# Rounding and value evictions moved from VectorE to ScalarE, with the value biases added by TensorE

### What does this kernel compute?

```python
Q = relu(x @ Wq + bq); K = relu(x @ Wk + bk); V = relu(x @ Wv + bv)
scores = einsum('bqhd,bkhd->bhqk', Qh, Kh) / sqrt(dh)      # key mask, causal mask, softmax
out = einsum('bhqk,bkhd->bqhd', attn, Vh) + x              # then a second layer norm
logits = xf @ router_w.T + experts_bias                    # of the expert phase
```

### Which lines change?

ScalarE, no longer VectorE, rounds the second part of each of the four query and key tiles of a sequence (at steps 12, 14, 19 and 22, before at 11, 13, 17 and 23). It also takes each value block from PSUM with the relu and copies the logits from PSUM. TensorE adds the biases of both with one more matmul per block, of 64 rows, of which two carry the rounded bias and what the rounding left, times ones; these rows are made once at the start. The values go straight into `v_aug`, of which there are three in place of two, and the tile `vtmp` and the relu over it are gone.

```diff
@@ -89,7 +89,7 @@
         cmask = sb("cmask", [P, 2, P], BF16)
         half = sb("half", [P, NT])
         zeros = sb("zeros", [P, rows_dram.shape[2] * C // P])
-        gamma_b, beta_b, bv_b = sb("gamma_b", [P, C]), sb("beta_b", [P, C]), sb("bv_b", [P, C])
+        gamma_b, beta_b = sb("gamma_b", [P, C]), sb("beta_b", [P, C])
         rbias_b = sb("rbias_b", [P, E])
         one = sb("one", [1, 1])
         bcol = sb("bcol", [P, 2 * NC])
@@ -113,15 +113,17 @@
         xhl = sb("xhl", [P, 2, NC, S], R32)
         qf, r1 = sb("qf", [P, 2 * NC, S]), sb("r1", [P, 2 * NC, S])
         parts = sb("parts", [P, 3, 2 * NC, S], BF16)
-        vtmp = sb("vtmp", [P, NT, C])
+
+        ones_rows, bias_rows = sb("ones_rows", [64, P], R32), sb("bias_rows", [64, C + E], R32)
         q_aug = [sb(f"q_aug{i}", [P, H, S], BF16) for i in range(2)]
         k_aug = [sb(f"k_aug{i}", [P, H, S], BF16) for i in range(2)]
-        v_aug = [sb(f"v_aug{i}", [P, NT, H, 32]) for i in range(2)]
+        v_aug = [sb(f"v_aug{i}", [P, NT, H, 32]) for i in range(3)]
         mx = sb("mx", [P, NT, H])
         nm = sb("nm", [P, 2, NT, 2, HH], BF16)
         negT = sb("negT", [2 * HH, 2, S], BF16)
         pT = sb("pT", [P, 2, GH, S])
+        bv_b = pT[:, 0, 0, 0:C]
         oTs = sb("oTs", [P, 2, S])
         rsum = sb("rsum", [P, NT, GH])
         y = sb("y", [P, NT, C])
...
@@ -181,14 +183,13 @@
         AT_V = (26, 27, 31, 32)
         AT_COPY = (14, 24, 34, 0)
         AT_NEG_OUT = (24, 1)
-        AT_RELU = 4
+        AT_V_ACT = (26, 28, 31, 33)
         AT_OUT_SQUARE = 12
         AT_SQUARE = 9
         AT_NORMALISE = (23, 29, 40, 5)
         AT_OUT = (9, 10, 13, 15, 16)
         AT_X_LOW = (5, 8)
-        AT_SECOND = (11, 13, 17, 23)
-        AT_V_OUT = (26, 28, 31, 33)
+        AT_SECOND = (12, 14, 19, 22)
         AT_NORM = (1, 2, 3, 14, 15, 18, 20, 24, 26, 41, 42)
         K_BANK, V_BANK, O_BANK = (1, 0, 0, 1), (0, 1, 1, 0), (0, 0, 1, 0)
@@ -443,6 +444,18 @@
                 fn(parts[:, 0, u], misc[K_BANK[k]][:], ACT.Relu, bias=bcol[:, u:u + 1], scale=scale)
                 fn(qf[:, u], misc[K_BANK[k]][:], ACT.Relu, bias=bcol[:, u:u + 1], scale=scale).then_inc(qf_ready, 1)
+            def second_part(b, k):
+                await_(act, r1_done, 2 * NC * b + k + 1)
+                u = TILE_ORDER[k]
+                fn(parts[:, 1, u], r1[:, u], ACT.Copy).then_inc(b1_done, 1)
+
+            def values_relu(b, q):
+                await_(act, v_ps, NT * b + q + 1)
+                await_(act, pv_done, NPV * (b - 2))
+                bank = misc[V_BANK[q]]
+                fn(v_aug[b % 3][:, q, :, 0:D], bank[:, 0:C].rearrange("p (h d) -> p h d", h=H), ACT.Relu)
+                fn(logits[:, b, q], bank[:, C:C + E], ACT.Copy).then_inc(vaug_done, 1)
+
             await_(act, bcol_ok, 1)
             def body(i, par, tail, attend, maxima, project, norm):
@@ -453,15 +466,14 @@
                         copy_out(i - 1, 3)
                     if s == AT_NEG_OUT[1] and attend:
                         copy_neg(i, 1)
-                    if s == AT_RELU and maxima:
-                        await_(act, v_out, NT * (i + 2))
-                        await_(act, pv_done, NPV * i)
-                        fn(v_aug[1 - par][:, :, :, 0:D], vtmp[:].rearrange("p t (h d) -> p t h d", h=H),
-                           ACT.Relu).then_inc(vaug_done, 1)
+                    if s in AT_V_ACT and project:
+                        values_relu(i + 2, AT_V_ACT.index(s))
                     if s in AT_X and project:
                         x_high(i + 2, AT_X.index(s))
                     if s in AT_K and project:
                         tile_out(i + 2, AT_K.index(s))
+                    if s in AT_SECOND and project:
+                        second_part(i + 2, AT_SECOND.index(s))
                     if s == AT_OUT_SQUARE and tail:
                         await_(act, a2_ready, i)
                         for q in range(NT):
@@ -490,14 +502,15 @@
             vec = nc.vector
             _, setup_mark, setup, _ = chain(dve, setup_sem, 0)
-            vec.memset(v_aug[0][:, :, :, D + 1:32], 0.0)
-            vec.memset(v_aug[1][:, :, :, D + 1:32], 0.0)
-            vec.memset(v_aug[0][:, :, :, D:D + 1], 1.0)
-            vec.memset(v_aug[1][:, :, :, D:D + 1], 1.0)
+            for k in range(3):
+                vec.memset(v_aug[k][:, :, :, D + 1:32], 0.0)
+                vec.memset(v_aug[k][:, :, :, D:D + 1], 1.0)
+            setup_mark(vec.memset(bias_rows[:].bitcast(F32), 0.0))
             vec.memset(zeros[:], 0.0)
             await_(dve, consts, 7)
             vec.tensor_copy(identb[:], identf[:])
             vec.tensor_copy(cmask[:], cmaskf[:]).then_inc(consts_dve, 1)
+            setup_mark(vec.memset(ones_rows[:].bitcast(F32), 1.0))
             await_(dve, w_in, 48)
             wst = qf[:].rearrange("p a (c n) -> p a c n", c=NC)
             for a in range(2):
@@ -510,6 +523,12 @@
             setup(vec.tensor_copy(wv[0][:, :, 0:C], wst[:, 2]))
             setup(vec.tensor_tensor(wv[1][:, :, 0:C], wst[:, 2], wv[0][:, :, 0:C].bitcast(F32), ALU.subtract))
             await_(dve, rows_in, 16 * 7)
+            for values, part in ((bv_b, slice(0, C)), (rbias_b, slice(C, C + E))):
+                rounded = xhl[0:64, 0, 0, part]
+                setup(vec.tensor_copy(rounded, values[0:64]))
+                vec.tensor_copy(bias_rows[0:1, part], values[0:1])
+                setup(vec.tensor_tensor(bias_rows[32:33, part], values[32:33], rounded[32:33].bitcast(F32),
+                                        ALU.subtract))
             for a in range(2):
                 vec.tensor_copy(browp[:, C * a:C * (a + 1)].rearrange("o (t d h) -> o t d h", t=NC, h=HT),
                                 brow[:, C * a:C * (a + 1)].rearrange("o (t h d) -> o t d h", t=NC, h=HT)
@@ -621,19 +640,6 @@
                 await_(dve, xh_done, NC * b + c + 1)
                 vec.tensor_tensor(xhl[:, 1, c], misc[1 - c][:], xhl[:, 0, c].bitcast(F32), ALU.subtract
                                   ).then_inc(xl_done, 1)
-
-            def second_part(b, k):
-                await_(dve, r1_done, 2 * NC * b + k + 1)
-                u = TILE_ORDER[k]
-                vec.tensor_copy(parts[:, 1, u], r1[:, u]).then_inc(b1_done, 1)
-
-            def values_out(b, q):
-                await_(dve, v_ps, NT * b + q + 1)
-                if q == 0:
-                    await_(dve, vaug_done, b)
-                bank = misc[V_BANK[q]]
-                vec.tensor_tensor(vtmp[:, q], bank[:, 0:C], bv_b[:], ALU.add)
-                vec.tensor_tensor(logits[:, b, q], bank[:, C:C + E], rbias_b[:], ALU.add).then_inc(v_out, 1)
             def row_maximum(b, u):
                 q, h, heads, keys = s_units[u]
@@ -718,10 +724,6 @@
                     if project:
                         if s in AT_X_LOW:
                             x_low(i + 2, AT_X_LOW.index(s))
-                        if s in AT_SECOND:
-                            second_part(i + 2, AT_SECOND.index(s))
-                        if s in AT_V_OUT:
-                            values_out(i + 2, AT_V_OUT.index(s))
                     if maxima and s in (NU2 - 1, NU - 1):
                         minus_maxima(i + 1, s // NU2)
                     if attend:
@@ -798,8 +800,9 @@
             def values(b, q):
                 for c in range(NC):
-                    last = three(misc[V_BANK[q]][:, 0:C + E], [xhl[:, a, c, P * q:P * (q + 1)] for a in range(2)],
-                                 [w[:, c] for w in wv], c == 0, c == NC - 1)
+                    three(misc[V_BANK[q]][:, 0:C + E], [xhl[:, a, c, P * q:P * (q + 1)] for a in range(2)],
+                          [w[:, c] for w in wv], c == 0, False)
+                last = mm(misc[V_BANK[q]][:, 0:C + E], ones_rows[:], bias_rows[:], start=False, stop=True)
                 last.then_inc(v_ps, 1)
             def mask_rows(b):
@@ -843,12 +846,12 @@
             def weigh(b, par, g, j):
                 if (g, j) == (0, 0):
-                    await_(pe, vaug_done, b + 1)
+                    await_(pe, vaug_done, NT * (b + 1))
                 await_(pe, exp_done, NU * b + last_unit[g, j] + 1)
                 if j == 0:
                     await_(pe, ot_copied, GROUPS * b + g - 1)
                 for n in range(GH):
-                    last = mm(oT[g % 2][32 * n:32 * (n + 1), P * j:S], v_aug[par][:, j, GH * g + n],
+                    last = mm(oT[g % 2][32 * n:32 * (n + 1), P * j:S], v_aug[b % 3][:, j, GH * g + n],
                               pT[:, j % 2, n, 0:S - P * j], start=j == 0, stop=j == NT - 1,
                               tile_position=(0, 32 * n), skip_group_check=True)
                 last.then_inc(pv_done, 1)
@@ -867,17 +870,17 @@
                         if tail:
                             await_(pe, o_normed, GROUPS * i - 1)
                         else:
-                            await_(pe, v_out, NT * (i + 2) - 1)
```

(17 more changed lines are left out.)

### What did one profiled run look like?

The page is one execution under the profiler, slowest core; times in us unless marked ns, Lnnn a source line. Parts: engine busy times, 40 slices in busy tenths (PEclk is TensorE's granted clock), DMA queues, the critical chain, the costliest instruction groups (busy, mean ns, idle before and its releaser), DMA issues.

```text
span 2393.6 us, 36846 instructions
## 1 busy us (share of the span) xinstructions
PE 1946.5 (81%) x13172; PEld 1403.8 (59%) x13172; DVE 1433.8 (60%) x3064; ACT 1009.3 (42%) x1935; POOL 1092.5 (46%) x880
## 2 busy tenths in 40 slices
PE   0478888888888898899156769999999999994776
PEld 0245455544444454554045558888888888883665
DVE  6578888888888888875512234444444444442554
ACT  0225555555555555566111124445445455441221
POOL 4434545544455444532365533444444444445553
PEclk9779989999999999999578789999999999996888
DMA  1766666677666666661344514444454454433453
GB/s 53 144 121 129 118 143 137 136 148 136 138 137 127 132 141 132 110 137 55 101 165 147 174 55 150 140 152 146 140 161 139 140 165 140 141 113 114 144 161 109
DMA packets 219930, 315.50 MB, mean 132 GB/s; under 512 B 18891, under 2 KB 180309, under 8 KB 213589
## 3 DMA queue, kind: packets, MB, share of 16 engines
q1 hardware_dynamic: 207508, 280.21, 47.1%
q0 software_dynamic: 12288, 33.57, 4.3%
HBM read 204.62 MB, written 109.08 MB: 131 GB/s over the span
## 4 chain that ended last, share of the span: by engine, by line
PE 38%; another core or an unknown queue 5%; issue 4%; DVE 2%; ACT 1%; DMA 1%; POOL 0%; DVEq 0%; SPq 0%; POOLq 0%
PE gu L1500 23%; PE yp L1516 13%; PE xt L1489 2%; DVE hf L1392 0%; ACT sil L1278 0%; DMA xr<-expert_rows 0%; ACT hid_h L1280 0%; POOL expert_rows L1235 0%; DVE acc L1448 0%; DVE sil L1349 0%; DVE acc L1409 0%; DVE sil L1350 0%; DVE hid_l L1394 0%; POOL w_dn_l L1227 0%
## 5 line engine op out<-in xcount | busy, mean ns | idle before, releaser
L1500 PE MATMUL gu<-xc,w_up_h 128*128 128x512 f32 x1760 | 573.4, 407 | 107.5 <-DVE hf L1392 45.6
L419 ACT ACTIVATE pT<-st_ps 128x512 f32<-128x512 f32 (+1 forms) x704 | 384.9, 557 | 446.9 <-PE st_ps L840 400.1
L641 DVE TENSOR_REDUCE mx<-s_ps 128x1 f32<-128x512 f32 (+3 forms) x704 | 437.0, 637 | 98.6 <-PE s_ps L819 82.0
L1500 PEld LDWEIGHTS gu<-xc,w_up_h 128*128 128x128 f32 x1760 | 335.4, 196 | 197.3 <-issue 106.3
L817 PE MATMUL s_ps<-k_aug,q_aug 97*128 97x512 bf16 (+3 forms) x1024 | 297.4, 323 | 137.5 <-DVE mx L641 131.3
L1227 POOL TENSOR_TENSOR w_up_l<-w_raw,w_up_h 128x512 fp32r<-128x512 f32 x164 | 210.2, 1304 | 426.2 <-ACT w_up_h L1273 426.2
L1278 ACT ACTIVATE sil<-gu 128x512 f32<-128x512 f32 x220 | 129.6, 589 | 551.1 <-PE gu L1500 371.4
L1500 PE MATMUL gu<-xc,w_up_l 128*128 128x512 f32 x880 | 354.6, 403 | 3.9 <-issue 3.6
L1392 DVE TENSOR_TENSOR hf<-sil,gu 128x512 f32<-128x512 f32 x220 | 151.2, 687 | 305.7 <-ACT sil L1278 249.1
L1516 PE MATMUL yp<-w_dn_h,hid_h 128*128 128x256 f32 x880 | 258.6, 294 | 49.5 <-issue 31.7
L838 PE MATMUL st_ps<-q_aug,k_aug 99*128 99x512 bf16 (+3 forms) x1024 | 288.3, 314 | 12.4 <-ACT pT L419 11.8
(11 more groups left out here) (195 smaller groups left out, 3263.5 us busy)
## 6 DMA issues: line engine op xcount, KB each, us to landing
w_raw<-in_L_ffn_w_dram SPq DMA_DIRECT2D x117, 512.0 KB, 5.3
part_scr<-parts SPq DMA_DIRECT2D x64, 384.0 KB, 4.1
q_aug<-part_scr SPq DMA_DIRECT2D x192, 128.0 KB
k_aug<-part_scr SPq DMA_DIRECT2D x192, 128.0 KB
expert_rows<-zeros SPq DMA_DIRECT2D x32, 640.0 KB, 5.2
xr<-expert_rows SPq DMA_DIRECT2D x39, 512.0 KB
expert_results<-yo SPq DMA_DIRECT2D x39, 512.0 KB, 3.3
x_sb<-in_L_attn_x_dram SPq DMA_DIRECT2D x16, 512.0 KB, 6.6
```

Source lines behind the costliest of these rows:

```text
L419: fn(pT[:, j % 2, h:h + heads, 0:w], unit_view(st_ps[u % 2], heads, w), ACT.Exp).then_inc(exp_done, 1)
L641: vec.tensor_reduce(mx[:, q, h:h + heads], unit_view(s_ps[u % 2], heads, keys), AX_X, ALU.max).then_inc(s_max, 2)
L1500: last = mm(gu[m % 2][:, a], w_up[wpar][x][:, a, c, P * m:P * (m + 1)], xc[par][:, y, c], start=k == 0, stop=k == 3 * NC - 1)
```

### How fast was the old version?

| | before |
|---|---|
| median of 3 runs (lowest to highest) | 2385.97 us (2380.54 to 2399.36) |
| the profiled execution: time, span | 2395.51 us, 2393.6 us |
| granted TensorE clock, mean over the span | 0.912 |
| busy over the span: PE, DVE, ACT, POOL | 1946.5, 1433.8, 1009.3, 1092.5 us |
| busy in the stretch 600 to 700 us: PE, DVE, ACT, POOL | 84.8, 83.8, 57.0, 46.9 us |
| granted clock in that stretch | 0.97 |
| start of the same step of two iterations on VectorE | 650.07 and 715.38 us |

### What was predicted before the run?

VectorE and TensorE were taken to bound the attention phase by turns. About 3.4 us won, less TensorE and ScalarE costs, netted about 2.5 us in some 15 iterations, 38 us: forecast 2348 us, between 2308 and 2384.

### Faster or slower?

New time over old: 1.0084, so slower.

The changed kernel takes 2404.03 us (median of 11 runs, 2398.81 to 2422.32) against 2385.41 us of the kernel before beside it: slower by 0.8%, ratio 1.0084, 95% interval 1.0057 to 1.0112. 2348 us was forecast, and the forecast range ended at 2384 us.

What follows compares the result with a forecast made beforehand.

Steps and rivals of the forecast that it cites:

- the long cast: One VectorE cast per iteration, 2.18 us, in the attention phase, said to lie where VectorE is the limit.
- the first two value blocks: VectorE's work on these blocks and their logits, 0.41 and 0.15 us each, said to lie where VectorE is the limit.
- A lighter VectorE wins TensorE's idle time of 7.7 us per iteration: Steady attention phase: TensorE's plain scores idle for VectorE's maxima, 7.7 us of each 65.3 us iteration, winnable by lightening VectorE.
- the two casts in them: VectorE's 2.18 us cast and its last cast per iteration, both said to lie where VectorE is the limit; counted 2.6 us.
- Four more matmuls of 0.28 us, half of it paid: TensorE per iteration: four added matmuls, 1.1 us together, half of it where VectorE waits for TensorE.
- ScalarE's first rounding holds up the squares by 0.4 to 0.6 us: Per iteration, the rounding comes ahead of squares for which VectorE already waited 2.00 us; that much is lost.
- The rest of ScalarE's new work falls into its idle time: Four roundings of at most 0.68 us and four value blocks, less one relu: most said to fill ScalarE's idle time.
- The strongest way to a slower kernel: If 4 us of added ScalarE work all delayed the exponentials, iterations grow about 2 us, to some 2415 us.

### Why was the prediction wrong?

The main cause of the slower kernel is the four bias matmuls per sequence on TensorE, in the one stretch of the iteration where TensorE was already the limit. Without them, the rest of the change unaltered, the kernel took 2378.7 us in place of 2404.0: they cost 25 us, more than the whole loss of 19 us.

The larger part of the distance to the forecast is a win that did not come. Without the bias matmuls the kernel was only some 6 us faster than before, where the forecast, leaving out its charge for them, has about 46 us. In terms of one iteration: the long cast was counted with 2.18 us and gave about 0.4; the first two value blocks were counted with 1.1 us and gave nothing; the matmuls were charged with 0.57 us and took 1.64. The three make about 4.0 us, which accounts for the distance between the 2.5 us forecast as won and the 1.46 us lost. Point by point:

- *A lighter VectorE wins TensorE's idle time of 7.7 us per iteration: the wait is real, but little of the work was taken from where it lies.* TensorE's waits for VectorE's maxima lie in the first 26 of 44 steps, about 6 us per iteration, and in the last three, about 1.8 us; in steps 26 to 41, in which the values are taken, there were none, and TensorE was busy for 15.33 of 15.40 us before the change. The prediction counted the first two value blocks as won there. They were not: even without the bias matmuls that stretch took 16.29 us in place of 15.50, and with the whole change VectorE only waits longer for scores, 80.2 us in place of 40.4 us within 600 us. The step failed because it looked at whether VectorE itself stood beside a wait. Whether the other engine waits, in that very stretch, was the question to ask. (The pieces that the prediction names add up to 3.7 us rather than its 3.4; that changes nothing here.)
- *The long cast of 2.18 us is won in full: wrong.* It was a wait beside GpSimd. With GpSimd's addition beside it cut to a few columns, and nothing done to the cast, the cast took 1.16 us; the other casts of the same shape take 0.42 us. With the cast gone the wait passed on: the next three operations on four elements a partition took 0.31, 1.08 and 0.17 us behind the cast, now take 1.1 us each, and end within 0.02 us of three GpSimd operations; the stretch as a whole became 0.38 us shorter, the same with only the rounding moved. The Trainium skill, page "SBUF — State Buffer", section "SBUF: two separate sides", says of the port pair that VectorE and GpSimd share that it is an exclusive lock, held for a whole instruction. The trace agrees, with those three pairs of ends. In all, the first 26 steps became 0.87 us shorter, where the prediction counted 2.6 us for the two casts in them.
- *Four more matmuls of 0.28 us, half of it paid: mis-sized threefold.* One put 0.41 us between its neighbours, and all of it was paid: 1.64 us per iteration, not 0.57. The 0.28 us was not a price at all; matmuls of that length follow each other every 0.12 us. What made this one dear is its 64 rows among matmuls of 128: padded with zeros to 128 rows it cost 0.12 us in the trace. The Trainium skill, page "TensorEngine Tiling (Array Packing)", lists 64 rows as a row-tiling mode under "Available Configurations" and says under "Key Properties" that a change of mode drains TensorE. The 0.21 us ahead of it and 0.32 us behind it, where 0.12 us is usual, fit that; that a drain is what they are, no run here shows. The share of the shape in the lost time is less certain: the padded kernel took 2395.1 us, 9 us less, where the starts give 64 x 0.29 = 19 us, and the intervals overlap. In the one profiled execution of each, the attention phase ended 11.3 us sooner with the padded matmuls and 21.0 us sooner without any.
- *ScalarE's first rounding holds up the squares by 0.4 to 0.6 us: right.* VectorE's median wait for them was 2.00 us wherever VectorE rounds and 2.52 us wherever ScalarE does, with the values moved or not.
- *The rest of ScalarE's new work falls into its idle time: not quite.* With the rounding alone moved the kernel took 2369.1 us; with the values moved as well, but no bias matmul, 2378.7 us. So even free of its matmuls the second half of the change loses some 10 us (7 us by the end of the attention phase in the profiled executions). About 1.6 us of it is the longer setup (VectorE reaches its first layer norm at 26.2 in place of 24.6 us). For the rest the trace of the changed kernel shows ScalarE taking the last value block and its logits ahead of the copy that TensorE's next transposes wait for, with one exponential between them:

```profile
675.68 0.38 ACT L456 ACTIVATE v_aug<-misc 128x256 f32<-128x256 f32 x1
675.94 0.18 ACT L457 ACTIVATE logits<-misc 128x8 f32<-128x8 f32 x1
...
676.48 0.63 ACT L425 ACTIVATE oTs<-oT 128x512 f32<-128x512 f32 x1
...
676.68 0.38 PE L841 MATMUL st_ps<-q_aug,k_aug 99*128 99x512 bf16 x1
...
677.25 0.52 PE L862 MATMUL misc<-identf,oTs 128*128 128x128 f32 x3
```

  The transposes start 0.57 us after the last column scores, 0.28 us in the kernel before. It is 0.56 or 0.57 us in each of nine iterations without the bias matmuls too, and 0.27 or 0.28 us in each with only the rounding moved: 0.29 us per iteration, some 4.6 us over 16 by an estimate from these starts. No run put the copy ahead of the value block, so that this is the cause of the loss is not shown, and a few us stay open.
- *The strongest way to a slower kernel, added ScalarE work delaying the exponentials: not what happened.* The kernel with only the rounding moved to ScalarE was faster by 0.7%, and the whole change lost through TensorE. That this way's 2415 us came nearer to 2404 than the forecast did is luck: the time went elsewhere.

### What carries over to other kernels?

Before work is taken off an engine, look in that very stretch at who waits: if the other engine is busy from end to end there, as TensorE was here, little can be won, and what is put on that engine is likely to be paid in full. Price a matmul by the distance between the starts of its neighbours, and keep it in the shape of its neighbours. An instruction that is long only once in an iteration may be waiting inside its own span; here taking it out handed the wait to the next ones.

### What did the runs show of the hardware?

- A 64-row float32r matmul of 264 columns among 128-row ones took 0.41 us of TensorE's sequence, the same matmul with 128 rows 0.12 us, both at a granted clock of 1.00.
- Three VectorE operations on four elements a partition, of a kind that takes about 0.16 us where GpSimd has nothing to do, lasted 1.1 us beside GpSimd operations on SBUF and ended within 0.02 us of them, with no idle time shown ahead of them: the wait is inside the busy time, so a busy VectorE can be a waiting one.
- Cutting one 2.34 us GpSimd operation per sequence, on an engine that is busy for 46% of the span, made the kernel 22 us faster in a single run (2364.3 against 2386.2 us).
